# Fill of an attention and expert layer reordered: bias sums, operand parts, key rows and expert weights

**Trace summary.** The page is one execution under the profiler, slowest core; times in us unless marked ns, Lnnn a source line. Parts: engine busy times, 40 slices in busy tenths (PEclk is TensorE's granted clock), DMA queues, the critical chain, the costliest instruction groups (busy, mean ns, idle before and its releaser), DMA issues.

```text
span 211.7 us, 4706 instructions; the slowest of 8 cores (205.9 to 211.7 us)
## 1 busy us (share of the span) xinstructions
PE 185.9 (88%) x1610; PEld 89.3 (42%) x1610; DVE 164.3 (78%) x439; ACT 144.0 (68%) x214; POOL 133.5 (63%) x154
## 2 busy tenths in 40 slices
PE   2799376969898999997999999999999999988993
PEld 2446132413443545452545354534444333334573
DVE  7766846634259888987888889898999999989713
ACT  4966311153335978796869786978998999999811
POOL 8975210043269989697997997979777667761000
PEclk9999955555589999999999999999999999999978
DMA  6401369786001474232423342335256253000001
GB/s 120 125 0 14 82 182 271 167 256 206 13 2 34 110 213 98 84 71 109 92 89 52 131 83 99 60 126 147 58 159 166 42 149 136 0 3 3 0 3 51
DMA packets 7635, 20.15 MB, mean 95 GB/s; under 512 B 1623, under 2 KB 3291, under 8 KB 7483
## 3 DMA queue, kind: packets, MB, share of 16 engines
q1 hardware_dynamic: 7355, 19.80, 34.9%
q10 hardware_dynamic: 256, 0.05, 0.1%
HBM read 15.85 MB, written 0.46 MB: 77 GB/s over the span
## 4 chain that ended last, share of the span: by engine, by line
PE 45%; DVE 25%; DMA 7%; issue 7%; POOL 5%; SPq 5%; ACT 4%; DVEq 0%; ACTq 0%; POOLq 0%
DVE biased_s L565 14%; PE ps L917 9%; PE ps L845 8%; PE ps L899 7%; DVE z L583 6%; PE ps L877 6%; DMA w1n<-w1T 4%; DMA bias_rel<-bias_h 3%; PE ps L824 3%; SPq L336 3%; PE ps L826 2%; PE ps L825 2%; SPq L332 2%; ACT qs L723 2%; PE ps L819 1%
## 5 line engine op out<-in xcount | busy, mean ns | idle before, releaser
L565 DVE CUSTOM_DVE_ANT_0 biased_s<-ps,bias 128x512 f32<-128x512 f32 x128 | 82.9, 685 | 26.9 <-PE ps L877 26.5
L445 POOL TENSOR_TENSOR z<-st,bias 128x512 f32<-128x512 f32 x66 | 83.9, 1281 | 21.5 <-ACT st L730 19.0
L737 ACT ACTIVATE pT<-z 128x1024 f32<-128x1024 f32 x64 | 67.5, 1063 | 0.3 <-DVE z L583 0.2
L730 ACT COPY st<-ps 128x512 f32<-128x512 f32 x66 | 37.8, 588 | 17.7 <-PE ps L899 17.1
L877 PE MATMUL ps<-ks,qs 72*128 72x512 bf16 x128 | 45.7, 413 | 2.4 <-DVE negmax L565 1.1
L917 PE MATMUL ps<-pT,vu 128*9 128x128 f32 x1024 | 42.0, 274 | 0.6 <-ACT oT L717 0.6
L583 DVE TENSOR_TENSOR z<-ps,bias 128x512 f32<-128x512 f32 x62 | 41.5, 685 | 1.1 <-PE ps L899 0.8
L899 PE MATMUL ps<-qs,ks 98*128 98x512 bf16 x128 | 38.9, 384 | 0.8 <-DVE z L583 0.6
L917 PEld LDWEIGHTS ps<-pT,vu 128*9 128x9 f32 x1024 | 23.9, 90 | 17.5 <-issue 12.4
L824 PE MATMUL ps<-xh,w1h 128*128 128x512 f32 x32 | 19.1, 597 | 8.8 <-DVE gsig L548 6.1
L877 PEld LDWEIGHTS ps<-ks,qs 72*128 72x128 bf16 x128 | 11.5, 103 | 34.1 <-issue 16.3
(11 more groups left out here) (120 smaller groups left out, 173.5 us busy)
## 6 DMA issues: line engine op xcount, KB each, us to landing
bias<-bias_rel SPq DMA_DIRECT2D x16, 704.0 KB, 4.3
ks<-parts_k SPq DMA_DIRECT2D x48, 48.0 KB
w1n<-w1T SPq DMA_DIRECT2D x4, 512.0 KB, 5.4
qs<-parts_q SPq DMA_DIRECT2D x48, 24.0 KB
w2s<-w2T SPq DMA_DIRECT2D x1, 1024.0 KB, 9.9
comb_all<-x_k SPq DMA_DIRECT2D x2, 256.0 KB, 4.1
x_own<-x_q SPq DMA_DIRECT2D x1, 256.0 KB, 5.6
result_dram<-y SPq DMA_DIRECT2D x2, 128.0 KB, 1.9
```

The costliest lines, as they stand in the source:

```text
L445: nc.gpsimd.tensor_tensor(z[:, k % Z_BUF, n, :], st[:, at % ST_BUF, :], bias[:, (k // QT) % BIAS_BUF, off:off + Q], ALU.add).then_inc(s_ga, 1)
L565: nc.vector.tensor_tensor_reduce(biased_s[:, n, :], ps[:, n, :], bias[:, h % BIAS_BUF, off:off + 512], -1.0, HIGHEST, ALU.add, ALU.min, ne ...
L730: nc.scalar.copy(st[:, at % ST_BUF, :], ps[:, key_bank(i // 2) + i % 2, :]).then_inc(s_mvd, 1)
L737: nc.scalar.activation(pT[:, k % PT_BUF, :, :], z[:, k % Z_BUF, :, :], ACT.Exp).then_inc(s_e, 1)
```

**Old kernel.**

| | before |
|---|---|
| median of 3 runs | 215.54 us (213.56 to 215.61) |
| the profiled execution's own time | 213.51 us |
| its span on the slowest core (core 7) | 211.7 us |
| spans of the 8 cores | 205.9 to 211.7 us |
| TensorE busy | 185.9 us (88%) |
| VectorE busy | 164.3 us (78%) |
| ScalarE busy | 144.0 us (68%) |
| GpSimd busy | 133.5 us (63%) |
| granted TensorE clock, mean of core 7 | 0.908 |

**Reference program.**

```python
xn = layernorm(x)                                  # x: (4, 1024, 128)
k, v, q = split(xn @ w_in)                         # 16 heads of 8 columns
scores = q k^T / sqrt(8) + bias[head, i - j]       # bias: sum of 21 bumps a*exp(-|s|*(d-o)^2)
attn = softmax(scores) @ v
a, g = split(attn @ w_gate + b_gate)
p = softmax(xn @ router_w.T); combine = top 2 of 8 of p
h = xn @ w1[e].T                                   # per expert: gate half, up half
y = sum_e combine[e] * (h_up * silu(h_gate)) @ w2[e].T
out = x + a * sigmoid(g) + y
```

**Change tried.**

- On TensorE the second and third bias sums come ahead of the second and third projection; the first `gate` and `up` come ahead of the value projection; the second unit's `gate` and `up` go from the fill into step 0.
- All three first parts are made by ScalarE (two were VectorE's). ScalarE copies the bias sums right after the first of them.
- The bias store is issued ahead of the row loads. The last key rows of head 0 are issued on ScalarE's queue, ahead of the value copies. A head's query rows are issued together, then its key rows.
- The second load of expert weights (experts 2 and 3) comes right behind the first instead of among the head loads; `w1_high` and `w1_rest` of experts 2 and 3 go to later steps, 4 and 8 instead of 2 and 7, and 5 and 9 instead of 3 and 8.
- GpSimd makes the first expert's `w1_rest` ahead of the queries' last part; the first `gate_sigmoid` and `times_up` go behind the first maximum.
- `keep_busy` is added with counts of 0, so it issues no matmul.

```diff
-    FIRST = [(-1, -1, -1, -1, -1, 3, 5), (-1, -1, -1, 1, 1, 4, 6)]
-    LATER = [(k, 1, 1, 1, 2, 3, 5) for k in (1, 3, 6, 8, 11, 14, 16, 19, 22, 24, 27, 30, 32, 35)]
+    FIRST = [(-1, -1, -1, 0, 0, 4, 5), (0, 0, 1, 1, 1, 4, 6)]
+    LATER = [(k, 1, 1, 1, 2, 3, 5) for k in (2, 4, 6, 8, 11, 14, 16, 19, 22, 24, 27, 30, 32, 35)]
...
-    HIGH_AT = [None, None, 2, 7, 12, 17, 22, 27]
-    SPLIT_AT = [None, None, 3, 8, 13, 18, 23, 28]
+    HIGH_AT = [None, None, 4, 8, 12, 17, 22, 27]
+    SPLIT_AT = [None, None, 5, 9, 13, 18, 23, 28]
...
+    FILL_ROWS, FILL_MAX = 0, 0
...
                 def load_rows(h):
                     if h >= ROWS:
                         sp.wait_ge(s_t, 2 * QT * (h - ROWS + 1))
+                    load_q_rows(sp, h)
                     for n in range(NPART):
-                        load_q_rows(h, n)
-                        load_k_rows(h, n)
+                        load_k_rows(sp, h, n)
...
                 load_w1(0)
-
+                load_w1(1)
+
+                sp.wait_ge(s_bc, 1)
+                sp.dma_start(bias_dram.rearrange("h (n c) -> n h c", c=512), bias_h[:, :]).then_inc(s_bst, 16)
                 sp.wait_ge(s_z, ROWS)
                 sp.wait_ge(s_p1[1], 1)
                 sp.wait_ge(s_p1[2], 1)
-                load_k_rows(0, 0)
-                sp.wait_ge(s_bc, 1)
-                sp.dma_start(bias_dram.rearrange("h (n c) -> n h c", c=512), bias_h[:, :]).then_inc(s_bst, 16)
+                load_k_rows(sp, 0, 0)
+                sp.wait_ge(s_p2, 3)
+                load_k_rows(sp, 0, 1)
                 sp.wait_ge(s_zq, 1)
                 sp.wait_ge(s_p3q, 1)
-                load_q_rows(0, 0)
-                sp.wait_ge(s_p2, 3)
-                load_k_rows(0, 1)
-                load_q_rows(0, 1)
-                load_q_rows(0, 2)
-                sp.wait_ge(s_p3, G)
-                load_k_rows(0, 2)
+                load_q_rows(sp, 0)
                 sp.wait_ge(s_bst, 16)
                 load_bias(0)
+                sp.wait_ge(s_p3, G)
                 load_rows(1)
                 load_bias(1)
                 sp.dma_start(w2s[:, :, :, :], w2T).then_inc(s_w2, 16)
                 load_rows(2)
-                load_w1(1)
                 load_bias(2)
...
@@ gpsimd
                 w1_high(pool, nc.gpsimd.tensor_copy, 0)
+                w1_rest(0)
                 pool.wait_ge(s_p2, 1)
                 nc.gpsimd.tensor_tensor(part(0, 2), resid[:, 0, :], part(0, 1), ALU.subtract).then_inc(s_p3q, 1)
-                w1_rest(0)
                 w1_rest(1)
@@ vector
-                first_part(dve, nc.vector.tensor_scalar_mul, 0)
                 first_rest(0, 0)
-                first_part(dve, nc.vector.tensor_scalar_mul, 2)
                 first_rest(2, 1)
                 first_rest(1, 2)
...
-                gate_sigmoid(0)
-                times_up(0)
@@ scalar
+                first_part(act, nc.scalar.mul, 0)
+                act.wait_ge(s_bs, 1)
+                nc.scalar.copy(bias_h[:, :], ps[0:RB * HCOL, B_SUM, :]).then_inc(s_bc, 1)
+                first_part(act, nc.scalar.mul, 2)
                 first_part(act, nc.scalar.mul, 1)
                 second_part(0, 0)
-                act.wait_ge(s_bs, 1)
-                nc.scalar.copy(bias_h[:, :], ps[0:RB * HCOL, B_SUM, :]).then_inc(s_bc, 1)
                 second_part(2, 1)
                 second_part(1, 2)
+                tanh(act, 0)
+                act.wait_ge(s_z, ROWS)
+                act.wait_ge(s_p3, G)
+                load_k_rows(act, 0, NPART - 1)
                 act.wait_ge(s_vz, 1)
...
                 w1_high(act, nc.scalar.copy, 1)
-                tanh(act, 0)
-                tanh(act, 1)
@@ tensor
                 bias_sums(0)
                 turn_tokens(0, 1)
                 turn_tokens(1, 0)
+                bias_sums(1)
                 pe.wait_ge(s_win, 16)
                 project(0, 0)
+                bias_sums(2)
                 project(1, 2)
-                bias_sums(1)
                 project(2, 1)
-                bias_sums(2)
...
                 mm.then_inc(s_lg, 1)
+                gate(0)
+                up(0)
                 for n in range(KT // 4):
...
-                gate(0)
-                up(0)
-                gate(1)
-                up(1)
+                keep_busy(FILL_ROWS)
```

More of the change, by code:

```diff
@@ L305, in part, with load_q_rows, load_k_rows @@
             return parts_q[:, n, :] if j == 0 else parts_k[:, n, (j - 1) * 512:j * 512]
+        def load_q_rows(eng, h):
+            for n in range(NPART):
+                eng.dma_start(qs[n * RPART:(n + 1) * RPART, h % ROWS, :],
+                              parts_q[h * HD:(h + 1) * HD, :, :]).then_inc(s_rl[h % ROWS], 16)
+        def load_k_rows(eng, h, n):
+            eng.dma_start(ks[n * RPART:(n + 1) * RPART, h % ROWS, :],
+                          parts_k[h * HD:(h + 1) * HD, n, :].unsqueeze(1).to_broadcast([HD, NPART, S])
+                          ).then_inc(s_rl[h % ROWS], 16)
         def first_part(eng, scale, j):
@@ L330, in _ @@
             def _(sp):
[L331 to L338, removed]
                 def load_rows(h):
@@ L394, in _ @@
                 for k in range(LAST):
-                    if k == 9:
+                    if k == 10:
                         load_w1(3)
@@ L808, in warm_up, with keep_busy @@
                         nc.tensor.transpose(ps[:, B_P[0], 0:P], ident[:, :], ident[:, :])
+                def keep_busy(n):
+                    pe.wait_ge(s_id, 3)
+                    pe.wait_ge(s_p1[1], 1)
+                    pe.wait_ge(s_bc, 1)
+                    for i in range(n):
+                        nc.tensor.matmul(ps[:, B_SUM, :], ident_b[:, :], part(1, 0), start=True, stop=True)
                 def turn_tokens(i, g):
@@ L995, in _ @@
                         scores(k)
+                    if k == 0:
+                        keep_busy(FILL_MAX)
                     if k == TURN_COMB:
```

**Forecast.** The prediction took TensorE at half clock to bound the fill, where the change acts; 215.5 us less about 5 us of TensorE's idle time up to the eighth step's maximum gave 210.5 us, range 204.5 to 214.8 us.

**After the run.** Run time went down by 1.3%.

| | before | after |
|---|---|---|
| median | 214.73 us (13 runs, 212.87 to 216.18) | 211.83 us (13 runs, 210.82 to 214.65) |
| the profiled execution's own time | 213.51 us | 211.81 us |
| its span on the slowest core | 211.7 us (core 7) | 210.0 us (core 0) |
| spans of the 8 cores | 205.9 to 211.7 us | 204.4 to 210.0 us |

The ratio is 0.9868, with a 95% interval of 0.9829 to 0.9908: 2.8 us faster. Busy times hardly move (TensorE 185.4 us, VectorE 162.2 us), so it is an affair of waits and of the order of work in the fill.

What follows compares the result with a forecast made beforehand.

Steps and rivals of the forecast that it cites:

- Sum: 215.5 less 5: Whole kernel: about 5 us of TensorE's idle time up to the eighth step's maximum goes, giving about 210.5 us.
- The early weight load removes the other wait: Fill: the 7.75 us wait up to 44.56 us for the second load of expert weights, ahead of routing-row copies, goes.
- TensorE's work up to the eighth step is the same: Fill, from 27.62 to 60.37 us: only TensorE's idle time goes, about 5 us of 32.75.
- That head start is mostly given back, to about 29.4 us: Fill: bias store some 2.4 us earlier, first maximum near 28 us, but second unit's gate product moves from 27.62 to 29.4.
- the key-row load on ScalarE's queue, priced at under 1 us: Fill: this load and the parts moved from VectorE to ScalarE cost or save under 1 us.
- TensorE at half clock sets the time there: Fill, before steady steps: TensorE bounds the time, granted clock 0.51 at 26 to 32 us, 0.50 at 38 to 44 us.
- The branch of another 4 us from a full clock some 8 us earlier: Fill: if denser work brings the full clock back some 8 us earlier, another 4 us goes.
- The way to slower: Fill: TensorE, idle longer before the first step, gets full clock 8 us later, costing 4 us: 217.5 us; slower by over 1%: 0.09.

**Why the prediction was right in direction and too high in gain.**

It named 210.5 us for a time of 215.5 us, 5 us of gain; the medians of the later runs give 211.83 and 214.73 us, 2.8 us by the ratio of 0.9868. Its range, 204.5 to 214.8 us, and its most likely outcome, faster by over 1%, hold the result.

**The main cause is the order of the units' work around the first steps.** (Attention goes in steps, each with scores on TensorE and a maximum on VectorE; the experts go in units, each with a gate and an up product on TensorE and a gate step on VectorE between them and the next unit.) The first scores go ahead of the second unit's gate and up products, and the next two units go a step later, so TensorE hardly waits behind these products for other engines. With this schedule alone, put into the kernel before, the kernel took 212.88 against 214.96 us, a ratio of 0.9883 (0.9811 to 0.9955), where the whole change has 0.9868. With everything but the schedule it took 213.58 against 214.96 us (0.9936, no interval). The traces say the same of TensorE's idle time between the second unit's gate product and the eighth step's maximum. On the cores with a granted clock of 0.50 to 0.52 over that stretch it was 2.6 to 4.6 us before, 2.6 us with the early weights alone, 2.8 us with everything but the schedule, and 1.0 us with the schedule alone, with the whole change, and with the whole change but late weights. On the slowest cores that idle time fell from 4.56 to 1.05 us, TensorE's busy time there by 3.1 us (the first scores, and one down product that now runs past the point where the clock is full again), and the product starts 3.2 us later. 3.5 and 3.1 less 3.2 is 3.4 us, by which the eighth maximum comes sooner (60.37 to 57.01 us). At the end of these two traces 1.7 us of that are left (211.7 and 210.0 us).

**"Sum: 215.5 less 5": the sum leaves out a delay that the prediction itself names.** It put the second unit's gate product 1.8 us later (from 27.62 to 29.4 us), kept TensorE's work from there to the eighth maximum, and took 5 us of idle time out. What starts the stretch later counts against what is saved in it: by its own terms the eighth maximum comes 3.2 us sooner, not 5, and the time is 212.3 us. The slowest cores' 3.4 us lie near that by luck, for each of the three terms was off: the product started 3.2 us later instead of 1.8, 3.5 us of idle time went instead of 5 (there were only 4.56 us), and 3.1 us of busy time went instead of none.

**"The early weight load removes the other wait": this step failed.** The prediction took the 7.75 us that the chain gave to the weights as a source of some 5 us. With the early load alone the kernel before took 213.06 against 214.62 us, 1.5 us of gain. In the changed kernel, with load and rounding put back late, ScalarE again stood 3.7 us for the weights and the ratio was 0.9889 against 0.9868, no difference beyond the intervals. TensorE had waited only 1.9 us for a copy behind these weights; the rest of ScalarE's wait was covered by half-clock matmuls. With the schedule in place TensorE doesn't wait for that copy even where the weights come late.

**"TensorE's work up to the eighth step is the same": wrong by 3.1 us**, of which the first scores and one down product, above, are 2.9 us.

**"That head start is mostly given back, to about 29.4 us": right in kind, mis-sized.** The first maximum came at 28.81 us (forecast: near 28 us), but the gate product at 30.86 us and the second maximum at 34.25 instead of 32.52 us. More than the head start was given back. The product stands behind both halves of the first maximum and the gate step, 2.05 us from the first maximum's start, where the prediction has 1.4 us (29.4 less 28); the other 0.8 us are the first maximum's own lateness. That maximum needs the bias of head 0, which landed at 28.61 us, and VectorE, which the router's chain held until 28.77 us instead of 26.75 us. The chain was late because the key-row load on ScalarE's queue, priced at under 1 us, took 1.60 us there (21.50 us), and before that ScalarE stood for the last parts; the value copies and the router's exponential came behind, the latter at 24.16 us instead of 22.15 us. But the row load isn't what the product's start hung on. In the kernel before with the schedule alone that load is on SyncE's queue and the chain ends at 26.4 us (mean of the cores; changed kernel 29.2 us), yet the product starts at 31.4 us against 31.5 us, because VectorE waits there for the bias, which lands at 29.2 us (changed kernel 29.1 us). What cost the time is that the gate step stands behind the first maximum. With the first gate step and up product moved ahead of the router's chain the kernel took 207.60 us, 4.2 us less than the changed kernel. So this cost, which the change itself brought, is larger than the 2.2 us by which the forecast gain was too high; a part of the 4.2 us comes by the clock (22.6 instead of 27.3 us at half clock), and how much isn't separated. The Trainium skill (DMA: Bandwidth & Descriptors, section "Issuing engines are not separate DMA queues") says that issuing from several engines saves only the time that the sequencer needs to issue. The traces fit that, and show the reverse side: the engine that helps pays it, here 1.60 us ahead of the value copies, while the issues of key rows on SyncE's queue took 0.68 to 0.86 us each in the kernel before up to 30 us.

**"TensorE at half clock sets the time there": confirmed.** With 36 filler matmuls in the two waits the granted clock stayed at 1.00 on three cores throughout the fill, the mean half-clock time fell from 27.3 to 8.5 us, and the kernel took 208.07 us, a ratio of 0.9735 instead of 0.9868, although it did more work. The Trainium skill (TensorE: Matmul & The Clock Gate, section "What's actually happening") says that the throttled clock is the default and that activity releases it. The traces agree at these waits: on the slowest core 0.50 comes in behind the wait of 3.8 us and goes on behind that of 4.5 us, and 1.00 goes on past them on all eight cores where they are filled. On five of the cores the clock still fell later, at 35.5 to 40.1 us, behind idle pieces of at most 0.76 us each, while the other three kept it with much the same busy time; what sets them apart stays open.

**The branch of another 4 us from a full clock some 8 us earlier** came in part: on the slowest cores the clock was full again at 56.9 instead of 60.3 us, and 31.6 us of half clock became 27.3 us as a mean of the cores, which at twice the rate is an estimated 2 us on work that TensorE bounds. On the two slowest cores the fill to the eighth maximum was at 0.50 both times, so there it paid only behind that.

**The way to slower**, a longer idle TensorE and a later clock, was half real: TensorE was idle longer (1.46 us busy at 26 to 32 us, before 3.90 us), but the clock came back sooner, not later. That fewer gaps in the work behind are the reason is likely but wasn't shown by itself.

What stays open: whether the preparation (bias sums first, parts on ScalarE, rows reordered) adds anything on top of the schedule. 0.9883 and 0.9868 can't be told apart with these intervals; the tenth maximum came at 61.7 us with the schedule alone and at 60.9 us with the whole change. Without the schedule the first maximum was 3.1 us late. By times alone the schedule isn't set apart from the early weights either (0.9883 and 0.9929, intervals that overlap); it is by TensorE's idle time. The row load on ScalarE's queue wasn't undone by itself. The first maximum stood 0.2 us behind the bias's landing on the slowest core and 0.4 us as a mean of the cores, so at that point an estimated 0.4 us is the most that it can have cost.

**What to carry to other kernels.**

A long wait on the chain can be worth far less than its length: look up how long the engine that bounds the stretch itself waited (here 1.9 us behind a wait of 7.75 us, and 1.5 us gained) before counting the gain. When a stretch gets shorter but starts later, both go into the sum. When work is moved behind a milestone to bring the milestone forward, follow the moved work too; a small step of another engine on which it depends may go into a gap of a serial chain, which here ended no later for it (28.76 and 28.77 us), and that was worth more than the whole change (4.2 against 2.8 us). In this fill, where TensorE starves, a wait was paid twice, as idle time and as half clock for what follows: filling the two waits, without ending them, gave 2.9 us.

**What the runs showed of the hardware.**

- Eight cores that run the same program keep the half clock for very different times: 10.2 to 30.7 us in the fill of the kernel before with the early weights, 17.1 to 30.7 us with the gate step ahead of the router, 0 to 20.5 us with fillers. Their tenth maximum spreads over 5 to 10 us, and the kernel's time is that of the slowest.
- The granted clock can fall without a long wait: with fillers it fell on five cores at 35.5 to 40.1 us, though from 26 us until then TensorE was never idle for more than 0.76 us at a time.
- The issue of one load of key rows (48 KB) took 1.30 to 1.61 us on ScalarE's queue in five kernels, while SyncE was issuing too: 1.58 to 1.61 us on the cores with even numbers, 1.30 to 1.35 us on those with odd ones. On SyncE's queue in the kernel before the 47 such issues up to 30 us took 0.68 to 0.86 us; of the 33 from 30 to 40 us eight took 1.13 to 1.73 us.
